# Rows normalised in place, one turned per leading step, batch 1 split on POOL, last output rows summed on chip

## What was changed

Rows are normalised in place (in `xt` and, from row 4 on, in `probsT`), and the buffers `xn` are gone; the experts' tiles that lay in them get a buffer of their own. Only rows 0 to 3 are turned ahead of the steps, rows 4 to 15 one per leading step. VectorE splits batch 0 alone; batch 1 is projected through the task bank and split on POOL, after it has made scale and shift of rows 0 to 7 and before those of rows 8 to 15. All statistics come ahead of the steps on VectorE. The first exponential waits for all stores of rows, as it writes over `probsT`. For the last batch the output rows (x and experts so far) are loaded, the bias is added to them on VectorE, VectorE multiplies and adds the projection from PSUM, and a plain store of SyncE writes the rows.

```diff
-    at = {-10: ("l", 0), -8: ("l", 1), -7: ("q", 2), -6: ("k", 2), -5: ("v", 1), -4: ("l", 2), -3: ("c", 0),
-          0: ("l", 3), ROUTE: ("route", 0)}
+    at = {-11: ("l", 0), -7: ("l", 1), -6: ("q", 2), -5: ("k", 2), -4: ("c", 0), -3: ("l", 2), -2: ("v", 1),
+          1: ("l", 3), ROUTE: ("route", 0)}
...
 def hidden_rows(step):
     at = step + LEAD
-    return (2 * at, 2 * at + 1) if 0 <= at < 4 else (at + 4,) if 4 <= at < 12 else ()
+    return (2, 3) if at == 0 else (at + 3,) if 0 < at <= 12 else ()
...
-        xn = sb("xn", [P, 4, T, D])
...
-        th, gated, xe = (xn[:, n].rearrange("p t d -> p (t d)") for n in range(3))
+        ffn = sb("ffn", [P, 3, S])
+        th, gated, xe = (ffn[:, n] for n in range(3))
...
@@ sync: store_xn, order of the queue @@
-                sp.dma_start(xn_rows[b * S:(b + 1) * S, :].rearrange("(t p) d -> p t d", p=P), xn[:, b % 4]
+                sp.dma_start(xn_rows[b * S:(b + 1) * S, :].rearrange("(t p) d -> p t d", p=P), x_of_row(b)
                              ).then_inc(xn_out[b % 4], DMA)
...
+            store_xn(0)
             store_parts(0)
             fill_stacks(0)
+            for b in range(1, 4):
+                store_xn(b)
             store_parts(1)
             fill_stacks(1)
-            for b in range(2):
-                store_xn(b)
             set_one_rows()
-            for b in range(2, 6):
+            for b in range(4, 7):
                 store_xn(b)
...
-                if -LEAD <= step < 10 - LEAD:
-                    store_xn(step + LEAD + 6)
+                if step < 9 - LEAD:
+                    store_xn(step + LEAD + 7)
...
+            last_rows = slice((B - 1) * S, B * S)
+            sp.wait_ge(added, DMA * (5 * B - 1))
+            sp.dma_start(att_sum, out_rows[last_rows, :].rearrange("(t p) d -> p t d", p=P)).then_inc(base_in, DMA)
             store_oT(B - 1, 1, 3)
             load_den(B - 1, 1)
             store_rden(B - 1, 1)
             spread_rden(B - 1, 1)
+            sp.wait_ge(last_made, 1)
+            sp.dma_start(out_rows[last_rows, :].rearrange("(t p) d -> p t d", p=P), att).then_inc(last_out, DMA)
+            sp.wait_ge(last_out, DMA)
@@ tensor @@
             turn_row(0)
-            first_qk(0)
-            turn_row(1)
-            first_qk(1)
-            project_v(TASK_NO["v", 0], 0)
+            first_qk()
             pe.wait_ge(weights_in, DMA * N_WEIGHTS)
             pe.wait_ge(wqk_made, 3)
             nc.tensor.matmul(psum[:, BIAS, P:P + D], bv_wide[:], wo[:], start=True, stop=True).then_inc(bias_done, 1)
-            for b in range(2, 6):
-                turn_row(b)
+            turn_row(1)
+            for n in range(2):
+                project_qk(TASK_NO["qk"[n], 1], 1, n)
+            project_v(TASK_NO["v", 0], 0)
+            turn_row(2)
+            hidden_row(0)
+            hidden_row(1)
+            turn_row(3)
...
-                    elif j == 1 and step < 10 - LEAD:
-                        turn_row(step + LEAD + 6)
+                    elif j == 1:
+                        turn_row(step + LEAD + 4)
@@ scalar @@
                 act.wait_ge(ln_step, LN_STEPS * (ROW_GROUP[b] + 1))
-                if b >= 4:
-                    act.wait_ge(xn_out[b % 4], DMA * (b // 4))
-                    act.wait_ge(xT_done, b - 3)
-                elif b == 1:
+                if b == 1:
                     act.wait_ge(xn_made, 1)
                 for t in range(T):
-                    last = nc.scalar.activation(xn[:, b % 4, t, :], x_of_row(b)[:, t, :], ACT.Identity,
+                    last = nc.scalar.activation(x_of_row(b)[:, t, :], x_of_row(b)[:, t, :], ACT.Identity,
                                                 bias=shift[:, b, t:t + 1], scale=rstd[:, b, t:t + 1])
...
+            act.wait_ge(bias_made, 1)
+            save_qk(TASK_NO["q", 1], 1, 0)
+            save_qk(TASK_NO["k", 1], 1, 1)
             act.wait_ge(v_ones_set, 1)
             save_v(TASK_NO["v", 0], 0, 0)
-            for b in range(2, 6):
+            layer_norm(2)
+            save_xT(2)
+            router_tanh(0)
+            layer_norm(3)
+            router_tanh(1)
+            save_xT(3)
+            for b in range(4, 7):
                 layer_norm(b)
-                save_xT(b)
-            layer_norm(6)
...
+                    if m == 0:
+                        after_all(act, xn_out, DMA * B // 4)
...
-                    if j == 1 and step < 10 - LEAD:
-                        save_xT(step + LEAD + 6)
+                    if j == 1 and step < 0:
+                        save_xT(step + LEAD + 4)
                         if step < 9 - LEAD:
                             layer_norm(step + LEAD + 7)
...
             save_oT(B - 1, 3)
-            save_att(LAST_TASK, B - 1)
@@ vector @@
-            statistics(4, 6)
-            split_first(0)
-            statistics(6, 8)
-            split_first(1)
+            statistics(4, 8)
+            split_first()
             dve.wait_ge(bias_done, 2)
             dve.wait_ge(bout_in, DMA)
             nc.vector.tensor_tensor(bout_bv[:], psum[:, BIAS, P:P + D], bout_all[:], ALU.add).then_inc(bias_made, 1)
-            statistics(8, 12)
+            statistics(8, B)
+            hidden(0)
+            hidden(1)
...
-                    if j == 2:
+                    if j == 1:
                         for b in hidden_rows(step - 1):
                             hidden(b)
-                    if j == 3 and step < 4 - LEAD:
-                        statistics(step + LEAD + 12, step + LEAD + 13)
...
+            dve.wait_ge(base_in, DMA)
+            nc.vector.tensor_tensor(att_sum, att_sum, bout_bv[:].rearrange("p (a d) -> p a d", a=1)
+                                    .broadcast_to([P, T, D]), ALU.add).then_inc(base_made, 1)
             invert_den(B - 1)
+            dve.wait_ge(num_in, DMA * B)
+            dve.wait_ge(rden_in, DMA * B)
+            nc.vector.tensor_tensor(onorm, num, rden_all, ALU.mult).then_inc(norm_made, 1)
+            dve.wait_ge(base_made, 1)
+            dve.wait_ge(misc_done, LAST_TASK + 1)
+            nc.vector.tensor_tensor(att, misc.rearrange("p (t d) -> p t d", t=T), att_sum, ALU.add).then_inc(last_made, 1)
@@ gpsimd @@
-            for g in range(len(ROW_GROUPS)):
+            for g in range(3):
+                spread(g)
+            split_qk(1)
+            for g in range(3, len(ROW_GROUPS)):
                 spread(g)
...
-            normalise(B - 1)
-            add_attention(B - 1, LAST_TASK)
             after_sums()
```

More of the change, by code:

```diff
@@ L66 @@
 STEP_OF = {task: step for step, task in TASKS.items()}
-TASK_NO = {("v", 0): 0}
+TASK_NO = {("q", 1): 0, ("k", 1): 1, ("v", 0): 2}
 for _step in sorted(TASKS):
@@ L202, in attention_and_experts @@
         misc = psum[:, MISC, :]
-        FIRST_Q, FIRST_K, TURN, HIDDEN, BIAS = (0, 2), (1, 5), (3, 4), (5, 6), 6
+        FIRST, TURN, HIDDEN, BIAS = (0, 1), (3, 4), (5, 6), 6
         consts_in = sem("consts_in")
@@ L260, in attention_and_experts @@
         added = sem("added")
+        base_in = sem("base_in")
+        base_made = sem("base_made")
+        last_made = sem("last_made")
+        last_out = sem("last_out")
         def after(eng, semaphore, count):
@@ L319, in store_parts @@
                 for n in range(2):
-                    sp.wait_ge(split_step, SPLIT_STEPS * b + (5 * n + 5 if b < 2 else SPLIT_STEPS - 1 + n))
+                    sp.wait_ge(split_step, SPLIT_STEPS * b + (5 * n + 5 if b == 0 else SPLIT_STEPS - 1 + n))
                     at = 0
@@ L457, in turn_row @@
                 for t in range(T):
-                    last = nc.tensor.transpose(psum[:, TURN[b % 2], t * P:(t + 1) * P], xn[:, b % 4, t, :], ident)
+                    last = nc.tensor.transpose(psum[:, TURN[b % 2], t * P:(t + 1) * P], x_of_row(b)[:, t, :], ident)
                 last.then_inc(xT_done, 1)
@@ L476, in logits, with first_qk @@
                 return last
[L478 to L481, removed]
+            def first_qk():
+                pe.wait_ge(xT_made, 1)
+                for n, bank in enumerate(FIRST):
+                    nc.tensor.matmul(psum[:, bank, :], wqk[:, n, :], xT[:, 0], start=True, stop=True
                                      ).then_inc(qk_first, 1)
@@ L508, in score_for_max @@
                 b, r, a, m, chunk = score_tile(t, j)
-                if n == 2:
-                    pe.wait_ge(split_step, SPLIT_STEPS + 1)
                 if n == 0:
@@ L641, in save_qk @@
                 act.wait_ge(misc_done, no + 1)
-                after(act, split_step, SPLIT_STEPS * (b - 1) + n + 1)
+                after(act, split_step, SPLIT_STEPS * (b - 1) + n + 1 if b > 1 else 0)
                 nc.scalar.activation(raw[:, n], misc, ACT.Identity, bias=bqk[:, n:n + 1]).then_inc(misc_free, 1)
@@ L799, in layer_norm, with split_first @@
                 for t in range(T):
-                    last = nc.vector.tensor_scalar(xn[:, b % 4, t, :], x_of_row(b)[:, t, :], rstd[:, b, t:t + 1],
```

(20 more changed lines are left out.)

## What the kernel has to compute

```
x = L0_attn_x                                   # (16, 512, 128)
xn = _layernorm(x, axis=-1)
x = x + attn(xn, Wqkv, bqkv, Wout, bout) + ffn(xn, router_w1, router_w2, w1, w2, w3)

# attn
qkv = (x @ Wqkv + bqkv).reshape(B, L, 3, H, Hd)
q, k = apply_rope(q, k)
scores = einsum('bhqd,bhkd->bhqk', q, k) / sqrt(Hd)
out = einsum('bhqk,bhkd->bhqd', softmax(scores), v)
out = out.transpose(0, 2, 1, 3).reshape(B, L, D) @ Wout + bout

# ffn
router_logits = silu(hidden @ router_w1) @ router_w2
expert_probs = softmax(router_logits.transpose(0, 2, 1))
expert_weights, token_indices = top_k(expert_probs, 32)     # weights then divided by their sum
gate, value = silu(expert_inputs @ w1), expert_inputs @ w2
output = scatter_add(token_indices, (gate * value) @ w3 * expert_weights)
```

## Where the time went without the edit

| what | value |
|---|---|
| time, median of 3 | 943.75 us (942.0 to 945.08) |
| the profiled execution: time, span | 941.55 us, 939.7 us |
| busy in the span: PE, DVE, ACT, POOL | 86%, 79%, 74%, 42% |
| granted TensorE clock, mean | 0.939 |
| chain that ended last, share by engine | PE 67%, DVE 15%, ACT 7%, issue 5%, DMA 4% |
| POOL, one 128x512 product of a split (L994) | 1395 ns |
| DMA xn_rows<-xn, 256 KB, median from issue to landing | 2.7 us |

### Profiler output for the unedited kernel

One profiled execution on the slowest core, in us unless ns is written; L12 is line 12 of the kernel. 1 busy time (PEld: TensorE's weight loads), 2 busy tenths in 40 slices (PEclk: granted clock), 3 DMA queues, 4 the chain that ended last, 5 costly groups with the idle time before them and its releaser, 6 DMA issues.

```text
span 939.7 us, 14700 instructions
## 1 busy us (share of the span) xinstructions
PE 804.7 (86%) x5034; PEld 235.9 (25%) x5034; DVE 746.8 (79%) x1307; ACT 690.8 (74%) x1365; POOL 398.8 (42%) x389
## 2 busy tenths in 40 slices
PE   4058878859999999999999999999999999999960
PEld 2022211212222222232223232223223232323210
DVE  6337898949898988898989888898998888898400
ACT  2156466748888787878888888888888888888870
POOL 4402300044817282836454553637283818144131
PEclk9568787979999999999999999999999999999995
DMA  9932153227373737382736363445446554632121
GB/s 258 217 108 57 52 145 126 67 71 153 59 166 62 164 60 158 64 176 50 172 53 166 59 159 57 135 87 141 84 123 117 118 107 117 110 55 27 37 32 36
DMA packets 93884, 98.80 MB, mean 105 GB/s; under 512 B 16421, under 2 KB 82470, under 8 KB 90662
## 3 DMA queue, kind: packets, MB, share of 16 engines
q1 hardware_dynamic: 74098, 85.27, 37.1%
q0 software_dynamic: 19712, 12.59, 10.9%
HBM read 53.78 MB, written 47.19 MB: 107 GB/s over the span
## 4 chain that ended last, share of the span: by engine, by line
PE 67%; DVE 15%; ACT 7%; issue 5%; DMA 4%; SPq 1%; POOL 1%; ACTq 0%; DVEq 0%; POOLq 0%
PE psum L546 22%; PE psum L517 16%; DVE mx L842 8%; PE psum L608 7%; PE psum L534 7%; ACT probsT L753 4%; PE psum L614 4%; PE psum L491 3%; DVE xn L908 2%; PE psum L554 2%; PE psum L469 2%; ACT xn L738 2%; PE psum L496 2%; DMA stack_dram<-split 1%; DMA xn_rows<-xn 1%
## 5 line engine op out<-in xcount | busy, mean ns | idle before, releaser
L842 DVE TENSOR_REDUCE mx<-psum 128x1 f32<-128x512 f32 x1024 | 646.3, 681 | 111.3 <-PE psum L517 109.3
L753 ACT ACTIVATE probsT<-psum 128x512 f32<-128x512 f32 x1024 | 566.9, 599 | 155.4 <-PE psum L534 152.2
L517 PE MATMUL psum<-k_stack,q_stack 48*128 48x512 bf16 x1024 | 327.4, 392 | 33.4 <-DVE mx L842 27.7
L534 PE MATMUL psum<-q_stack,k_stack 50*128 50x512 bf16 x1024 | 323.1, 389 | 3.3 <-ACT probsT L753 3.1
L546 PE MATMUL psum<-probsT,v_ones 128*32 128x512 f32 x2048 | 276.9, 612 | 8.2 <-ACT oT L709 7.3
L517 PEld LDWEIGHTS psum<-k_stack,q_stack 48*128 48x128 bf16 x1024 | 68.6, 94 | 391.6 <-DVE mx L842 359.5
L1018 POOL DMA_INDIRECT lg<-xn_rows,idx_all x64 | 62.7, 980 | 113.3 <-DMA out_dram<-in_L_attn_x_dram 94.8
L1035 POOL DMA_INDIRECT out_dram<-xt,idx_all x64 | 101.3, 1583 | 19.4 <-issue 14.6
L608 PE MATMUL psum<-xn,w 128*128 128x512 f32 x128 | 72.0, 645 | 3.0 <-DVE xn L908 2.3
L534 PEld LDWEIGHTS psum<-q_stack,k_stack 50*128 50x128 bf16 x1024 | 66.0, 94 | 19.4 <-ACT probsT L753 17.6
L994 POOL TENSOR_TENSOR full<-raw,consts 128x512 f32<-128x512 f32 x28 | 37.0, 1395 | 69.4 <-ACT raw L643 69.3
(11 more groups left out here) (98 smaller groups left out, 572.9 us busy)
## 6 DMA issues: line engine op xcount, KB each, us to landing
stack_dram<-split SPq DMA_DIRECT2D x32, 384.0 KB
q_stack<-stack_dram SPq DMA_DIRECT2D x30, 384.0 KB, 6.4
k_stack<-stack_dram SPq DMA_DIRECT2D x30, 384.0 KB, 9.0
stack_dram<-split SPq DMA_DIRECT2D x32, 256.0 KB
o_dram<-oT SPq DMA_DIRECT2D x256, 18.0 KB
stack_dram<-split SPq DMA_DIRECT2D x32, 128.0 KB
xn_rows<-xn SPq DMA_DIRECT2D x16, 256.0 KB, 2.7
out_dram<-in_L_attn_x_dram SPq DMA_DIRECT2D x16, 256.0 KB, 3.3
```

The costliest lines, as they stand in the source:

```text
L517: nc.tensor.matmul(psum[:, SM[n % 3], :], q_stack[rows, b % SLOTS, a, m * P:(m + 1) * P], k_stack[rows, b % SLOTS, a, :], start=True, stop ...
L534: nc.tensor.matmul(psum[:, ST[m % 3], :], k_stack[rows, b % SLOTS, a, i * P:(i + 1) * P], q_stack[rows, b % SLOTS, a, :], start=True, stop ...
L753: nc.scalar.activation(probsT[:, 4 * (step % 3) + j, :], psum[:, ST[m % 3], :], ACT.Exp, scale=SCALE).then_inc(exp_done, 1)
L842: nc.vector.tensor_reduce(mx[:, chunk % 2, at:at + 1], psum[:, SM[n % 3], :], AX_X, ALU.max).then_inc(max_done, 1)
```

## A guess before measuring

The prediction took the middle as bound by TensorE at a fixed pace and the head by waits through a row's store. From 943.75 us it took 21 (head) and 6 (tail), giving 917 us, range 908 to 928.

## On the chip

Run time went down by 4.4%.

| what | before | after |
|---|---|---|
| time, median of four runs | 944.41 us | 903.15 us (901.24 to 904.27) |
| ratio | | 0.956, 95% interval 0.953 to 0.959 |
| profiled execution: time, span | 941.55, 939.7 us | 904.27, 902.7 us |

The kernel is 41 us faster by the medians and 37.0 us by the two profiled spans. The 4 us between them are spread of the runs: the profiled execution after (904.27) is the slowest of its four, and the one before (941.55) is faster than every one of its four (942.0 to 947.0). The prediction was 917 us, with a range that began at 908.

A forecast was written before the change was run, and what follows sets the result against it.

The forecast's parts named there:

- The store ahead of the first maxima: Head: row 4's normalisation at 49.79 us waited for its buffer, held by a row store; head gain put at 21 us.
- the middle of the kernel: Middle: bound by TensorE at a fixed pace per step, so time taken from head or tail comes off the end.
- First maxima at 34 us: Head: first maxima estimated to start at 34 us in place of 55.87, 22 us earlier.
- the landing of the first heads: Head: some 7 us allowed for landing in the estimate of the first maxima at 34 us.
- The pace of the leading steps: Steps after the first maxima: nearly the same work, more turns, fewer hidden rows; old pace of 5.2 us each kept.
- POOL's split would hold row 8, 1 us: Head: POOL's batch 1 split, ten operations of about 1.3 us, may hold row 8 to about 44; 1 us off.
- The tail: 6 us forecast: End of kernel, from the last multiplication: 14.1 us before, near 8 after, so 6 us less.
- the new path: Tail: 0.7 DVE, 2.1 TensorE, 0.7 DVE, plain store of about 0.6 and 2.7; near 8 us with its ends.

## Looking back

### Why the prediction was right in direction and too small in size

**What made the kernel faster.** The prediction said 917 us (908 to 928) and the kernel took 903.15. The main cause is the store that held the head: row 4 could be normalised only when row 0's store had landed and freed its buffer, TensorE had rows 4 and 5 to turn ahead of its first scores, and so it stood idle from 27 to 51 us. Rows normalised in place, and nothing else, took the kernel from 942.4 to 924.7 us and the first maxima from 56.5 to 35.8 us. The tail alone gave 6.5 us (935.9). Putting two hidden rows of the router into a step again in the changed kernel cost 5.7 us (908.9 against 903.15), and putting batch 1's split back on VectorE 2.1 us (905.3), within the spread. These single steps add up to 32 of the 41 us between the medians (of 39, against the 942.4 of the later runs of the kernel before); the rest is not taken apart. It holds what the runs did not try singly (the statistics moved out of the leading steps, the place of the hidden row within VectorE's step) and the spread of the runs.

**What held that store.** Part of the answer is the order of SyncE's queue. In the kernel before VectorE had normalised row 0 by 10.9 us, and its store was issued only at 40.63, behind the moves of batch 1's stacks:

```profile
9.79 1.10 DVE L800 TENSOR_SCALAR xn<-xt,rstd,shift 128x128 f32<-128x128 f32 x4
...
40.63 0.97 SPq L289 DMA_DIRECT2D xn_rows<-xn  x2
...
51.49 1.12 PE L458 MATMUL psum<-consts,xn 128*128 128x128 f32 x4 [24.35 <-ACT xn L670]
```

In the changed kernel the same store is issued at 17.61 and has landed by 22.7, ahead of the scale of row 4 in the kernel before (29.6). So moving the stores forward in the queue, with the buffers kept, might have given part of the gain of this head; no run tried it.

**The store ahead of the first maxima: right.** The prediction named this wait as what bounds the head, and said that the middle of the kernel would pass an earlier start on to the end. From step 40 to step 240 the gain stays at 32.3 us. With the first maxima of the changed kernel held back by 25.3 us, the time grew by 23.6.

**First maxima at 34 us: mis-sized by 3 us.** The prediction allowed some 7 us for the landing of the first heads and named no row for it. Their k loads, 96 KB a piece, landed a median of 2.1 us after their issue at 26.75 (2.3 in the kernel before). TensorE made the scores at 30.36 and VectorE took them at 30.79, right behind the turning of row 3. The start came 25.7 us earlier, not 22.

**The pace of the leading steps: the step that failed.** The leading steps are the twelve, -12 to -1, that make maxima and no exponentials yet; a hidden row is the first layer of the router for one batch of 512 rows. The prediction took their pace from the kernel before, 5.2 us each, and kept it for the new ones. Twelve steps took 63.2 us before and 55.0 after, which is 8.2 us that were not in the sum. By the profiled spans the kernel gained 37.0 us where the sum had 27, so this term is 8.2 of the 10 us that were missing. The first six steps alone went from 34.8 to 23.8. The prediction had noted that there were fewer hidden rows in the leading steps and gave that no price.

The largest part that a run shows is a loop: with two hidden rows to a step, TensorE waits for VectorE and VectorE for TensorE once in each step. A step of that kind of the kernel before, from 64.10 to 69.05, with the waits in brackets:

```profile
64.10 1.90 DVE L842 TENSOR_REDUCE mx<-psum 128x1 f32<-128x512 f32 x3 [2.19 <-PE psum L517]
...
66.74 1.95 PE L469 MATMUL psum<-xT,rw_sb 128*128 128x512 f32 x4 [1.46 <-DVE late L786]
```

It took 4.95 us, nearly all of it at the full granted clock; the step ahead of it, with the clock at half (from 56.51 to 64.10), took 7.6. With the two rows put back alone into the changed kernel such a step took 4.34 (from 37.51 to 41.85), and with one row a step 2.99 (from 45.04 to 48.03), both at the full clock. So the second row costs 1.35 us a step. The other 0.6 appear in TensorE's wait for VectorE, 1.46 us before and 0.89 with the two rows put back; what shortened it, the statistics taken out or the earlier place of the hidden rows in VectorE's step, was not tried singly.

That the order of the work is the cause, and not the idle time ahead of it, is shown by one run above all: the changed order started at 56.07, behind 25 us of idle TensorE, took 22.6 us for six steps. The old order behind a wait filled with matmuls took 35.2, but the clock fell again in its first step. With the two rows put back alone the six steps took 29.6 us, so that loop is about half of the difference to 34.8. In the other half the granted clock within the steps has a share. In the old order the half clock fell on two of the four pairs, which took 3.78 and 3.55 us in place of 1.95, and in the changed one on its only pair (3.65). The second of these pairs makes a step of 7.5 us, where the run with the two rows put back has 5.3 at the full clock. No run tried the clock alone.

**POOL's split would hold row 8, 1 us: no such loss.** The prediction had ten operations of 1.3 us and row 8 at about 44 us. Four of the ten are casts that took 0.6 us each, and the ten were busy for 9.4 us. POOL had the scale of row 8 at 38.3 us and ScalarE took the row at 39.0, while the maxima went on. The split is worth little either way: back on VectorE it moved the first maxima 7.0 us later and the time by 2.1.

**What was given back, and not forecast.** The last six leading steps took 31.2 us, 2.8 more than before. In step -5 VectorE stood 2.83 us for the router's logits, whose moves wait in SyncE's queue among the stores of rows:

```profile
53.95 3.02 SPq L301 DMA_DIRECT2D router<-lg  x4
57.01 2.54 SPq L293 DMA_DIRECT2D xn_rows<-probsT  x4
59.60 2.89 SPq L301 DMA_DIRECT2D router<-lg  x4
```

That step took 8.41 us, and 5.49 before. With the first maxima held back by 25.3 us it took 5.49 too, so an earlier start reaches this wait sooner and gains nothing there.

**The tail: 6 us forecast, 7.5 by the rows.** From the multiplication to the end it went from 14.1 to 6.6 us. The prediction put the new path at 8, though its terms add up to 6.8; the rest, for ends, was not needed, as the plain store landed 2.3 us after its issue and the parts had hardly any time between them. In the profiled execution 2.6 us were lost again just before, where the granted clock fell to half at 876.8 us, in the last two steps. The new tail does not explain that fall: from step 240 to the last copy of sums the eight traces take 45.9, 47.1 and 51.4 us with the old tail and 47.1 to 51.4 with the new one. By the runs the tail is worth 6.5 us. The accumulating DMA's issue ended at 932.6 and the span 7.2 us later; the plain store's issue ended at 900.2 and the span 2.5 us later. The Trainium skill, in "DMA: Bandwidth & Descriptors", section "SWDGE vs HWDGE vs iDMA", says that a DMA which accumulates has to be issued from GpSimd while a plain one can go to SyncE. The traces agree: the first stands in POOL's queue, the second in SyncE's.

### What to carry to other kernels

A wait found at the head of a kernel has a pace behind it: before keeping the old pace, look at which engine waits for which inside one of the steps that follow, and price each piece of work that the change takes out of them. Here two engines hand two banks to and fro: with one item a step there was a step of slack between them, and with two items a step it was used up (2.99 and 4.34 us a step). When a buffer is freed by a store, look first at when the store could have been issued and when it was (10.9 and 40.63 us here). And where rows are kept in SBUF anyway, writing them in place takes a store off the path, at the price of one wait for all stores where the space is used again; here the last of them had landed at 66.9 us, 19 us ahead of step 0.

### What the runs showed of the hardware that was not expected

TensorE's granted clock in the wait was a matter of its own work and not of the time since the start. From 27.0 to 51.4 us the kernel before shows 0.50 with TensorE idle; with spare matmuls in the same stretch it is 0.93. It bought nothing: the kernel took 944.2 us against 942.4, and the clock fell to half again at 54.2 us, behind a stretch (50.0 to 54.2) in which TensorE, waiting for normalised rows, was busy for 0.98 of 4.20 us. The Trainium skill, "TensorE: Matmul & The Clock Gate", section "What's actually happening", says that the throttled state is the default and activity lifts it; the two stretches of the wait agree.

A small operation of POOL took three times as long beside VectorE's split. The same 128x16 multiplication in the changed kernel, first while VectorE splits and then while it reduces from PSUM:

```profile
17.02 0.80 POOL L994 TENSOR_SCALAR mean<-mean 128x16 f32<-128x16 f32 x1
...
33.86 0.26 POOL L994 TENSOR_SCALAR mean<-mean 128x16 f32<-128x16 f32 x1
```

The Trainium skill, "GPSIMD Engine Reference", section "1. Specifications", says that POOL shares its SBUF interfaces with VectorE and contends with VectorE's instructions that have two SBUF inputs or run in a two-port mode. At 17.02 VectorE subtracts two SBUF tiles, at 33.86 it reads PSUM, so the pair agrees with it. So does the multiplication by a constant that follows soon after: 0.69 us at 18.30, beside VectorE's next subtraction, and 0.25 at 34.47, beside a read of PSUM. Spans on POOL are rough, and no run changed VectorE's work beside these operations alone.
